# Layer 0's first transfers and small operands, rearranged in a conditional residual kernel

## What was changed

SyncE's queue carries x first, then B, the base weight and the shared weights. ScalarE's queue carries A, cond as one row of 16 and the bias as one row of 128. TensorE spreads cond over the partitions with a product against a row of ones, and turns the bias row into a column in the same way. B is loaded so that VectorE's transpose in blocks of 32 x 32 turns it whole, with an order of (expert, rank) of its own; TensorE brings A into that order by a product with a permuted identity that GpSimd writes. The scaling of A's second copy moves from GpSimd to ScalarE, that of its first from ScalarE to VectorE, and the indices of the top 2 are found after row 0's layer 0 matrix. The constants that TensorE multiplies at the start fall from 35 products to 18, with 4 more ahead of x's transposes, 3 instead of 2 ahead of row 0's layer 0 product and 4 instead of 2 behind it.

```diff
--- before.py
+++ after.py
@@ -57,8 +57,11 @@
 
     NSETS = 1 + 2 * B
 
-    BL = 2
-    Q = P // BL
+    E0 = 2
+    E2 = E // E0
+    OH = 4
+    OL = P // OH
+    assert E0 * R == 32 and OL == 32
 
     def weight_set(b, k):
         return 0 if k == 0 else 2 * b + k
@@ -73,25 +76,27 @@
             return ctx.enter_context(nc.semaphore(name))
 
         ident = sb("ident", [P, P])
+        order = sb("order", [P, P])
         tiny = sb("tiny", [P, 2])
         x_nat = sb("x_nat", [P, B, NT, D])
         xT = sb("xT", [P, T])
         xT_hi = sb("xT_hi", [P, T], F32R)
         xT_lo = sb("xT_lo", [P, T], F32R)
         a_sb = sb("a_sb", [P, D])
-        b_nat = sb("b_nat", [Q, E, BL * R])
+        b_nat = sb("b_nat", [P, E0, OH, R])
         wbase_sb = sb("wbase_sb", [P, D])
-        b_lr = sb("b_lr", [Q, BL, E, R])
         bT = sb("bT", [P, P])
         a_w = sb("a_w", [P, B, D])
         own_group = sb("own_group", [P, 1, E])
         cond_own = sb("cond_own", [P, B, E])
-        cond_col = sb("cond_col", [P, B])
         lora_scale = sb("lora_scale", [P, B])
         w0_eff = sb("w0_eff", [P, B, P])
         w0_hi = sb("w0_hi", [P, P], F32R)
         w0_lo = sb("w0_lo", [P, P], F32R)
+        bias0_row = sb("bias0_row", [1, P])
         bias0 = sb("bias0", [P, 1])
+        cond_nat = sb("cond_nat", [1, B * E])
+        ones_row = sb("ones_row", [1, P])
         cond_row = sb("cond_row", [P, B, E])
         top_val = sb("top_val", [P, B, 8])
         top_idx = sb("top_idx", [P, B, 8], U32)
@@ -136,8 +141,11 @@
         misc_ps = bank("misc_ps")
 
         busy_ps = acc_ps[1]
-        bT_ps = misc_ps
         xT_ps = [[gate_ps[0], gate_ps[1]], [acc_ps[1], acc_ps[1]]]
+        a_ps = up_ps[1]
+
+        cond_ps = misc_ps[:, 0:B * E]
+        bias0_ps = misc_ps[:, B * E:B * E + 1]
         w0_ps = [up_ps[0], misc_ps]
         x1_ps = [[up_ps[2], acc_ps[0]], [acc_ps[1]]]
 
@@ -148,11 +156,13 @@
         out_ps = [[acc_ps[0], misc_ps], [gate_ps[1], up_ps[1]]]
 
         x_in = [sem(f"x_in{b}") for b in range(B)]
-        condrow_in = sem("condrow_in")
+        cond_in = sem("cond_in")
         lora_a_in = sem("lora_a_in")
         lora_b_in = sem("lora_b_in")
         wbase_in = sem("wbase_in")
         bias0_in = sem("bias0_in")
+        bias0_ps_ready = sem("bias0_ps_ready")
+        bias0_ready = sem("bias0_ready")
         w_in = [[sem(f"w_in{s}_{m}") for m in range(3)] for s in range(NSETS)]
         gw_in = sem("gw_in")
         mask_in = sem("mask_in")
@@ -162,10 +172,13 @@
 
         tiny_ready = sem("tiny_ready")
         ident_ready = sem("ident_ready")
+        ones_ready = sem("ones_ready")
+        cond_ps_ready = sem("cond_ps_ready")
+        cond_row_ready = sem("cond_row_ready")
+        order_ready = sem("order_ready")
+        a_ps_ready = sem("a_ps_ready")
         xT_ps_ready = sem("xT_ps_ready")
         xT_ready = sem("xT_ready")
-        b_lr_ready = sem("b_lr_ready")
-        bT_ps_ready = sem("bT_ps_ready")
         bT_ready = sem("bT_ready")
         select_step = sem("select_step")
         a_w0_ready = sem("a_w0_ready")
@@ -228,15 +241,17 @@
         TAIL_ORDER = (1, 0)
         HALVES = [slice(0, T // 2), slice(T // 2, T)]
 
-        BUSY_AT_START = 35 * P
+        BUSY_AT_START = 18 * P
 
         block = ctx.enter_context(nc.Block())
 
         @block.sync
         def _(sp):
             x_v = x.rearrange("b (p n) d -> b p n d", n=NT)
-            sp.dma_start(b_nat[:], lora_b.rearrange("e (q l) r -> q e (l r)", l=BL)).then_inc(lora_b_in, 16)
             sp.dma_start(x_nat[:, 0], x_v[0]).then_inc(x_in[0], 16)
+            sp.dma_start(b_nat[:].rearrange("p e h r -> p e (h r)"),
+                         lora_b.rearrange("(e0 e2) (ol oh) r -> (e2 ol) e0 (oh r)", e0=E0, oh=OH)).then_inc(lora_b_in, 16)
+            sp.dma_start(wbase_sb[:], w_base).then_inc(wbase_in, 16)
             sp.dma_start(w_raw[:, 0, 0], shared_gate).then_inc(w_in[0][0], 16)
             sp.dma_start(w_raw[:, 0, 1], shared_up).then_inc(w_in[0][1], 16)
             sp.dma_start(w_raw[:, 0, 2].rearrange("p (c d) -> p c d", c=NC),
@@ -278,9 +293,14 @@
         def _(pool):
             nc.gpsimd.memset(tiny[:], 0.0).then_inc(tiny_ready, 1)
             nc.gpsimd.memset(ident[:], 0.0).then_inc(ident_ready, 1)
+            nc.gpsimd.memset(ones_row[:], 1.0).then_inc(ones_ready, 1)
             pool.wait_ge(ident_ready, 1)
             nc.gpsimd.affine_select(out=ident[:], in_=ident[:], compare_op=ALU.not_equal, fill=1.0, base=0,
                                     pattern=[[-1, P]], channel_multiplier=1).then_inc(ident_ready, 1)
+
+            pool.wait_ge(ident_ready, 2)
+            nc.gpsimd.tensor_copy(order[:].rearrange("p (e2 e0 r) -> p e2 e0 r", e0=E0, r=R),
+                                  ident[:].rearrange("p (e0 e2 r) -> p e2 e0 r", e0=E0, r=R)).then_inc(order_ready, 1)
 
             def split_lo(ws, m):
 
@@ -295,10 +315,6 @@
                 nc.gpsimd.tensor_tensor(x1[:, b], x1_hi[:, b].bitcast(F32), x1_lo[:, b].bitcast(F32), ALU.add) \
                     .then_inc(x1_ready, 1)
 
-            pool.wait_ge(lora_a_in, 16)
-            pool.wait_ge(select_step, 4)
-            nc.gpsimd.tensor_tensor(a_w[:, 1], a_sb[:], lora_scale[:, 1:2].to_broadcast([P, D]), ALU.mult) \
-                .then_inc(a_w1_ready, 1)
             for m in range(3):
                 split_lo(0, m)
             for s in range(STEPS):
@@ -328,29 +344,28 @@
 
         @block.scalar
         def _(act):
-            act.dma_start(cond_row[:].rearrange("p b e -> p (b e)"),
-                          cond.rearrange("b e -> (b e)").partition_broadcast(P)).then_inc(condrow_in, 16)
             act.dma_start(a_sb[:], lora_a.rearrange("e r c -> (e r) c")).then_inc(lora_a_in, 16)
-            act.dma_start(wbase_sb[:], w_base).then_inc(wbase_in, 16)
-            act.dma_start(bias0[:], b_base.rearrange("(p a) -> p a", a=1)).then_inc(bias0_in, 16)
+            act.dma_start(cond_nat[:], cond.rearrange("(a b) e -> a (b e)", a=1)).then_inc(cond_in, 16)
+            act.dma_start(bias0_row[:], b_base.rearrange("(a p) -> a p", a=1)).then_inc(bias0_in, 16)
 
             act.wait_ge(tiny_ready, 1)
             nc.scalar.activation(tiny[:, 1:2], tiny[:, 0:1], ACT.Gelu_apprx_tanh)
 
-            act.wait_ge(lora_a_in, 16)
-            act.wait_ge(select_step, 4)
-            nc.scalar.activation(a_w[:, 0], a_sb[:], ACT.Copy, scale=lora_scale[:, 0:1]).then_inc(a_w0_ready, 1)
             for half in range(2):
                 ts = slice(half * T // 2, (half + 1) * T // 2)
                 act.wait_ge(xT_ps_ready, half + 1)
                 nc.scalar.activation(xT[:, ts], xT_ps[0][half][:, ts], ACT.Copy).then_inc(xT_ready, 1)
+            act.wait_ge(a_ps_ready, 1)
+            act.wait_ge(select_step, 4)
+            act.wait_ge(a_w0_ready, 1)
+            nc.scalar.activation(a_w[:, 1], a_ps[:, 0:P], ACT.Copy, scale=lora_scale[:, 1:2]).then_inc(a_w1_ready, 1)
 
             def w_split(s, m):
                 act.wait_ge(w_in[s][m], 16)
                 nc.scalar.activation(w_hi[:, s, m], w_raw[:, s, m], ACT.Copy).then_inc(w_hi_ready, 1)
 
             def x1_upper(b):
-                act.wait_ge(bias0_in, 16)
+                act.wait_ge(bias0_ready, 1)
                 for half, bank in enumerate(x1_ps[b]):
                     ts = x1_columns(b, half)
                     act.wait_ge(x1_ps_ready, 2 * b + half + 1)
@@ -406,37 +421,43 @@
         def _(dve):
 
             dve.wait_ge(ident_ready, 2)
-            nc.vector.reduce_sum(own_group[:], ident[:].rearrange("p (a g o) -> p a g o", a=1, o=R), AX_X) \
+            nc.vector.reduce_sum(own_group[:, 0].rearrange("p (e0 e2) -> p e2 e0", e0=E0),
+                                 ident[:].rearrange("p (e2 e0 r) -> p e2 e0 r", e0=E0, r=R), AX_X) \
                 .then_inc(select_step, 1)
-            dve.wait_ge(condrow_in, 16)
             dve.wait_ge(select_step, 1)
-            nc.vector.tensor_tensor(cond_own[:], cond_row[:], own_group[:].to_broadcast([P, B, E]), ALU.mult) \
+            nc.vector.tensor_scalar(own_group[:], own_group[:], LORA_SCALING, None, ALU.mult).then_inc(select_step, 1)
+            cond_all = cond_ps.rearrange("p (b e) -> p b e", b=B)
+            dve.wait_ge(cond_ps_ready, 1)
+            dve.wait_ge(select_step, 2)
+            nc.vector.tensor_tensor(cond_own[:], cond_all, own_group[:].to_broadcast([P, B, E]), ALU.mult) \
                 .then_inc(select_step, 1)
+            nc.vector.tensor_copy(cond_row[:], cond_all).then_inc(cond_row_ready, 1)
+            dve.wait_ge(select_step, 3)
+            nc.vector.reduce_sum(lora_scale[:], cond_own[:], AX_X).then_inc(select_step, 1)
+            dve.wait_ge(cond_row_ready, 1)
             for b in range(B):
                 nc.vector.max(top_val[:, b], cond_row[:, b]).then_inc(topk_step, 1)
-            dve.wait_ge(select_step, 2)
```

(59 more changed lines are left out.)

## The computation

```python
# layer 0: base weight plus 8 LoRA experts of rank 16, mixed by cond
out = einsum('btc,oc->bto', x, W_base) + b_base
h = einsum('btc,erc->bter', x, As)
lora = einsum('bter,eor,be->bto', h, Bs, w)
x = x + out + lora * SCALING            # SCALING = 2
# layer 1: shared MLP and the top 2 of 8 skill MLPs (128 -> 512 -> 128), chosen by cond
w, sel = top_k(softmax(cond), 2); w = w / w.sum()
x = x + sum_k w_k * mlp(x, gate[sel_k], up[sel_k], down[sel_k]) + mlp(x, shared...)
# layers 2 and 3: x = x + x @ (sum_g cond[g] * (weight[g] * mask)).T + bias
```

## Baseline

| What | Value |
|---|---|
| median of 3 runs | 67.13 us (66.99 to 68.79) |
| the profiled execution's own time | 67.37 us |
| its span | 65.6 us |
| TensorE busy | 61.3 us, 93% of the span |
| VectorE busy | 48.5 us, 74% |
| ScalarE busy | 37.6 us, 57% |
| GpSimd busy | 25.5 us, 39% |
| share of the chain that ended last, TensorE | 80% |
| share of it, transfers | 8%, all of it the layer 0 bias |
| DMA packets | 8708, of which 1408 under 512 B |

### Profiler output for the unedited kernel

The page is one execution under the profiler, slowest core; times in us unless marked ns, Lnnn a source line. Parts: engine busy times, 40 slices in busy tenths (PEclk is TensorE's granted clock), DMA queues, the critical chain, the costliest instruction groups (busy, mean ns, idle before and its releaser), DMA issues.

```text
span 65.6 us, 1111 instructions
## 1 busy us (share of the span) xinstructions
PE 61.3 (93%) x309; PEld 51.0 (78%) x309; DVE 48.5 (74%) x97; ACT 37.6 (57%) x73; POOL 25.5 (39%) x28
## 2 busy tenths in 40 slices
PE   5989989999999999999999999999999999999830
PEld 5978768788888888888888888888888888888520
DVE  0163396787698686499999979979899945949650
ACT  0374336699987983997778664446644665060200
POOL 4010179378758577867655940000007000000400
PEclk9999999999999999999999999999999999999999
DMA  0798999999999300000000000000000000000224
GB/s 0 98 230 235 368 336 354 329 300 290 304 342 330 94 2 0 5 5 0 0 0 0 0 0 0 0 10 0 0 0 0 0 0 0 0 0 0 80 97 142
DMA packets 8708, 6.48 MB, mean 99 GB/s; under 512 B 1408, under 2 KB 7168, under 8 KB 8704
## 3 DMA queue, kind: packets, MB, share of 16 engines
q1 hardware_dynamic: 7984, 6.16, 32.1%
q10 hardware_dynamic: 720, 0.27, 1.8%
HBM read 5.91 MB, written 0.52 MB: 98 GB/s over the span
## 4 chain that ended last, share of the span: by engine, by line
PE 80%; DMA 8%; DVE 4%; ACTq 2%; issue 1%; ACT 1%; DVEq 0%
PE up_ps L642 9%; PE up_ps L648 8%; PE gate_ps L645 8%; PE up_ps L645 8%; DMA bias<-in_L_cond_b_base 8%; PE acc_ps L661 8%; PE acc_ps L658 8%; PE acc_ps L659 8%; PE gate_ps L642 8%; PE gate_ps L648 8%; DVE w_hi L443 1%; DVE out_sb L516 1%; PE up_ps L684 1%; ACTq L334 1%; ACT x_hi L357 1%
## 5 line engine op out<-in xcount | busy, mean ns | idle before, releaser
L288 POOL TENSOR_TENSOR w_lo<-w_raw,w_hi 128x512 fp32r<-128x512 f32 x15 | 19.4, 1294 | 11.0 <-ACT w_hi L350 7.8
L377 ACT ACTIVATE gelu_g<-gate_ps 128x512 f32<-128x512 f32 x24 | 14.3, 600 | 15.1 <-PE gate_ps L648 14.4
L510 DVE TENSOR_TENSOR h_lo<-up_ps,h_hi 128x512 fp32r<-128x512 f32 x23 | 15.7, 682 | 0.2
L502 DVE SCALAR_TENSOR_TENSOR up_ps<-up_ps,route_w,gelu_g 128x512 f32<-128x512 f32 x15 | 11.4, 758 | 5.5 <-PE up_ps L648 5.2
L370 ACT ACTIVATE h_hi<-up_ps 128x512 fp32r<-128x512 f32 x23 | 13.7, 595 | 0.6 <-DVE up_ps L500 0.6
L642 PE MATMUL up_ps<-x_hi,w_hi 128*128 128x512 f32 x24 | 9.3, 394 | 0.3 <-DVE w_hi L443 0.3
L658 PE MATMUL acc_ps<-h_hi,w_hi 128*128 128x512 f32 x23 | 9.4, 409 | 0.0
L648 PE MATMUL up_ps<-x_lo,w_hi 128*128 128x512 f32 x24 | 9.2, 390 | 0.0
L645 PE MATMUL gate_ps<-x_hi,w_lo 128*128 128x512 f32 x24 | 9.2, 390 | 0.0
L645 PE MATMUL up_ps<-x_hi,w_lo 128*128 128x512 f32 x24 | 9.2, 389 | 0.0
L661 PE MATMUL acc_ps<-h_lo,w_hi 128*128 128x512 f32 x23 | 9.0, 391 | 0.0
(11 more groups left out here) (104 smaller groups left out, 77.1 us busy)
## 6 DMA issues: line engine op xcount, KB each, us to landing
w_raw<-in_L_cond_skill_gate SPq DMA_DIRECT2D x4, 256.0 KB, 4.3
w_raw<-in_L_cond_skill_up SPq DMA_DIRECT2D x4, 256.0 KB, 4.8
w_raw<-in_L_cond_skill_down SPq DMA_DIRECT2D x4, 256.0 KB, 5.1
gw<-in_L_cond_weight SPq DMA_DIRECT2D x2, 512.0 KB, 6.3
x_nat<-in_x SPq DMA_DIRECT2D x2, 256.0 KB, 4.7
out<-out_sb SPq DMA_DIRECT2D x3, 128.0 KB, 1.7
w_raw<-in_L_cond_shared_gate SPq DMA_DIRECT2D x1, 256.0 KB, 5.2
w_raw<-in_L_cond_shared_up SPq DMA_DIRECT2D x1, 256.0 KB, 5.5
```

Of the source, the lines that this page charges most:

```text
L288: nc.gpsimd.tensor_tensor(w_lo[:, ws, m], w_raw[:, ws, m], w_hi[:, ws, m].bitcast(F32), ALU.subtract).then_inc(w_lo_ready, 1)
L377: nc.scalar.activation(gelu_g[:, s % GELUS], gate_ps[s % GATES][:], ACT.Gelu_apprx_tanh) \
L502: nc.vector.scalar_tensor_tensor(up[:], up[:], route_w[:, b, k - 1:k], gelu_g[:, s % GELUS], ALU.mult, ALU.mult).then_inc(h_ready, 1)
L510: nc.vector.tensor_tensor(h_lo[:, s % H_SLOTS], up_ps[s % UPS][:], h_hi[:, s % H_SLOTS].bitcast(F32), ALU.subtract).then_inc(h_lo_ready, 1)
```

## A guess before measuring

The prediction took the dense stretch's start, waiting on VectorE's up cast behind the bias, as the bound. Saving 0.3 there, with perhaps earlier gate weights, gave 0.3 to 0.7 us, likeliest 0.5: 66.6 us, range 65.8 to 67.4.

## Measured

Run time went up by 3.9%.

The changed kernel took 69.90 us (median of 4, 69.58 to 70.77) against 67.06 us before (median of 4): 1.039 times the time, 95% interval 1.034 to 1.044. It is slower by 2.8 us, and the profiled execution's span grew from 65.6 to 67.9 us. Of each kernel's four executions one was slower than the rest (68.79 and 70.77 us), and without it the medians are 66.99 and 69.71.

The account below looks back on a forecast made before the run.

Parts of the forecast that it names:

- the dense products of layer 1 move the end one for one: TensorE from about 11.5 us never idles (8.50 busy in 8.50 us), so the end moves as much as dense products start earlier.
- the bias as one row takes its wait away: Before layer 0's x_hi: without the wait for the bias, landed at 7.56, x_hi could start near 7.0 instead of 7.58.
- the layer 0 product start at 6.65 us as before: TensorE in layer 0: the start at 6.65 us was taken from the kernel before as the basis for x_hi near 7.0.
- the saved 0.5 us: Gain of 0.5 us at x_hi's start; only 0.3 counted with the gate transfer landing as before, since VectorE casts those weights first.
- VectorE turns B without TensorE's transposes, which gives back B's later start: Kernel start: B, queued behind x, comes at about 5.0 instead of 4.41; dropping TensorE's transposes and the second copy makes up for it.
- the shared gate weights come some 0.3 us earlier, although issued 0.4 later: Shared weight transfers: fewer small packets may bring gate weights some 0.3 us earlier, despite issue about 0.4 later behind B and base weights.
- The way named for a slower outcome: B and base weights land late, layer 0 product starts past 7.6, gate weights slip by 0.4; time then about 67.6 us.
- The later fetches of the experts' weights: Expert weight transfers: they have time, being first used after four steps of the dense stretch.
- the length of this cast: VectorE's cast of the shared up weights, before the dense stretch: 0.92 us, starting at about 8.3 instead of 8.57.

## Review

### Why the prediction was wrong

The measured outcome is 2.8 us slower, where 0.5 us faster was forecast. The main cause is TensorE's start. The change cut the constants that TensorE multiplies at the start from 35 to 18, which left it idle for 1.10 us before A's product. It also put two products that use hardly any of the array, 16 columns for cond and 1 column for the bias, on its way to x1. TensorE then ran layer 0 at its 1.2 GHz level until about 10.5 us, where the kernel before was at 2.4 GHz by 5.16 us. With both taken back (28 constants, which fill the time until A lands, and cond and bias by transfer) and the rest of the change left in, the kernel took 67.67 us instead of 69.90.

The loss divides by the runs' medians as follows. The rest of the change costs 0.7 us (67.67 - 66.99). The 18 constants in place of 28 cost 1.0 us (68.70 - 67.67). The narrow products cost 1.2 us on top (69.90 - 68.70), of which 1.05 is their own time at the lower level (0.54 + 0.51). Together that is 2.9 us. The split hangs on the order in which the parts are taken: with 35 constants the narrow products cost 1.0 us (68.76 - 67.77), and with 28 the four executions were 1.0 to 5.3 us above those without them (68.67 to 72.93 against 67.67).

Within the loss, the level's own part can be read from equal products. From x's transposes to the first of the two layer 0 products, with the bias product left out, the chain of the changed kernel has 0.85 + 0.73 + 0.43 + 0.43 + 0.32 + 0.96 = 3.72 us. The kernel with 35 constants and no narrow products, at the upper level there, has 0.44 + 0.41 + 0.39 + 0.22 + 0.17 + 0.70 = 2.33 us, a short wait for the base weight included. That is 1.4 us at least for the same work, of the 2.40 us by which the dense stretch starts later; the second layer 0 product adds 0.3 (0.75 against 0.43).

Point by point:

- That the dense products of layer 1 move the end one for one was right: from the first product on the shared up weights to the end of the span it is 55.97 us against 56.07.
- That the bias as one row takes its wait away was right in the mechanism. x_hi no longer waits for the bias. But the forecast had the layer 0 product start at 6.65 us as before, and it started at 8.86. This is the step that failed: what the change does to TensorE ahead of that product was put at nothing. x_hi waited 2.79 us for TensorE, and the saved 0.5 us never showed. Nor was a product needed for that saving. In the kernel with 28 constants and without the narrow products the bias was again sent as one piece a partition, but issued at 1.7 us instead of 2.25. It landed at 6.2 us instead of 7.56, and x_hi did not wait for it.
- That VectorE turns B without TensorE's transposes, which gives back B's later start, counted only what leaves TensorE, 0.3 us of B's transposes. (B came at 4.1 us, not at about 5.0 as forecast, so it needed no giving back.) What comes was not counted: 0.77 us for A's order, 0.54 for cond, 0.54 for four constants, 0.51 for the bias. All stand one behind the other on the path. The number of constants was not weighed at all, though in the kernel before taking 17 of them away costs 1.8 us by itself (68.75 against 66.99).
- That the shared gate weights come some 0.3 us earlier, although issued 0.4 later, missed in both halves. They were issued at the same time and landed 0.7 us earlier. VectorE took them up 2.2 us after they had landed, so it gained nothing.
- The way named for a slower outcome, late B, base and gate weights, was the wrong one. In the changed kernel they were no bound: the chain goes through TensorE from A on. Once TensorE was quick again the base weight did show, as a wait of 0.73 us.
- The later fetches of the experts' weights cost nothing, as forecast: from 11.5 to 20 us TensorE is busy for 8.50 of 8.50 us, as before.

The Trainium skill, "TensorE: Matmul & The Clock Gate", section "Part 1: The HAM clock gate", states that the throttled clock is the default and that activity releases it, and gives 107 ns between products of 128 columns when cold and 56 ns when warm. The traces agree: 35 constants in 3.89 us are 111 ns each in the kernel before, and four in 0.23 us are 58 ns each after the rise. The same section puts the cost of the ramp below 1% of a typical kernel span. Here the measurement decides otherwise: in the kernel before, 17 constants fewer made 67 us 2.2% longer (interval 1.3 to 3.0%).

Two things stay open. One is why the level rose so late with 28 constants and the narrow products: past 13 us in the profiled execution, against 10.5 us with 18 constants. That execution is one of the three of about 72.8 us, and some 1.9 us of it lie behind VectorE's last operation, where a store of the output took 3.6 us, and not 1.8 as in the changed kernel; the fourth execution took 68.67 us. The runs show only that without the narrow products the same 28 constants give the early rise.

The other is the 0.7 us that the rest of the change still costs. The profiled execution has the span and the start of the dense stretch (65.6 and 9.49 us) of the profiled execution of before (65.6 and 9.53), which was itself above its median. About 0.3 us of the 0.7 lies outside the span: the time is 2.0 to 2.1 us longer than the span in seven of its nine executions, and 1.7 to 1.8 in those of the kernel before. Why was not found. No run separated A's product, the place of the base weight in the queue and VectorE's new order.

### What to carry to other kernels

Products of constants at the start are part of the schedule: when an early wait moves or a product of a few columns goes in ahead of the real work, read again from the durations at which microsecond TensorE reaches its upper level. A transfer saved by a small product on TensorE is paid on the engine that already carries the path: at the lower level the one-column product took 0.51 us, where the transfer, issued earlier, was no longer waited for either. Earlier data is worth nothing until the engine that consumes it is ready.

### What the runs showed of the hardware that was not expected

- In the profiled execution with 28 constants and both narrow products TensorE was idle for only 0.16 us before A's product and still ran at 1.2 GHz until past 13 us. Filling an idle stretch did not by itself bring the level up.
- A float32 product of one column took 0.51 us at the lower level (0.31 at the upper), about as long as a pair of 128 columns (0.43). In the trace it is two products, each with a weight load of 0.28 to 0.33 us.
- VectorE's cast of the up weights took longer the more of it ran beside GpSimd's subtraction of the gate weights. In the kernel before it took 0.91 us, and GpSimd subtracted until 9.19 us, 0.62 us into it. In the changed kernel it took 0.42 us, begun at 11.12 after GpSimd had ended at 10.69. In between lie the kernels without the narrow products, 0.70 us with 0.43 beside GpSimd (35 constants) and 0.57 with 0.29 (28 constants). The forecast kept the length of this cast; the shorter one was no gain here, since TensorE was behind.
- The granted clock read 1.00 in every window shown and as the mean of every profiled execution, at both levels.
